# Local attention with scores computed once, probabilities turned on TensorE, and values taken per query

## What was changed

- The second set of scores, the split and turn of the maxima, and the constants for them go.
- The scores with the queries on the partitions stay in PSUM. VectorE reduces each of the six score banks of a sequence to row maxima and multiplies these by minus the inverse norm of the query. ScalarE then takes the exponential of each head's scores (128 queries by 128 or 192 keys) with a scale per query (the inverse norm of q) and a bias per query.
- So q is no longer multiplied by its inverse norm (only k is), and the factor 8 is folded into the rotation table of k.
- TensorE turns the probabilities in three 128x128 blocks per head; ScalarE copies the 384 columns of a head out of PSUM; the value matmul takes them as weights, with v (64 features and a column of ones) moving, so that its result has the queries on the partitions. The copy and the turn of the values go, and VectorE divides straight from PSUM.
- The two score units of the second tile, the turns of q and k, the maxima, exponentials and copies are put in a new order, and some PSUM banks are others.

```diff
@@ -80,8 +80,9 @@
     for tile in range(TPB):
         r = slice(128 * tile, 128 * tile + 128)
         for qk, s in ((0, sc[r]), (1, 1 / sc[r])):
-            rot[:, tile, qk, 0] = np.cos(ang[r]) * s
-            rot[:, tile, qk, 1] = np.sin(ang[r]) * s * sign
+            times = QK_SCALE if qk else 1.0
+            rot[:, tile, qk, 0] = np.cos(ang[r]) * s * times
+            rot[:, tile, qk, 1] = np.sin(ang[r]) * s * sign * times
     c[:, C_ROT:] = rot.reshape(128, -1)
 
     k = np.zeros((128, K_ALL), np.float32)
@@ -90,14 +91,6 @@
 
     key = np.arange(WIN + 128)[None, :] - WIN
     k[:, K_MQ:K_MQ + 192] = np.where((key <= p) & (key >= p - WIN), 0, NEG)
-
-    q = np.arange(128 + WIN)[None, :]
-    k[:, K_MK:K_MK + 192] = np.where((p <= q) & (q <= p + WIN), 0, NEG)
-    k[:, K_MK + 192:K_MK + 320] = k[:, K_MK:K_MK + 128]
-    for h in range(LH):
-        for part in range(3):
-            for r in range(2):
-                k[64 * r + part * H + h, K_MAX + h * 128:K_MAX + h * 128 + 128] = -1
     return c, k
 
...
@@ -141,7 +134,11 @@
 
         run = (4, 6, 2)
 
-        mring = (0, 1, 4, 5)
+        mring = (0, 1, 4, 5, 0, 1)
+
+        lunits = [(0, 0, 4, 0), (0, 0, 4, 1), (1, 0, 2, 0), (1, 0, 2, 1), (1, 2, 2, 0), (1, 2, 2, 1)]
+        exps_after = (4, 8, 10, 12, 14, 16)
+        tbank = (6, 7, 4, 5)
 
         def cols(b):
@@ -196,6 +193,11 @@
         mxT = sb("mxT", [128, TOK], BF16)
         PT = sb("PT", [128, 4, 2, N])
         oraw = sb("oraw", [128, 2, 512])
+        probs_first = PT[:, 0:2].rearrange("p a b n -> p (a b n)").rearrange("p (h k) -> p h k", h=LH)
+        probs_second = PT[:, 2:4].rearrange("p a b n -> p (a b n)").rearrange("p (h k) -> p h k", h=LH // 2)
+        ptx = sb("ptx", [128, 2, 384])
+        probs_T = [oraw[:, :, :].rearrange("p r n -> p (r n)")[:, 384 * n:384 * n + 384] for n in range(2)] \
+            + [ptx[:, n, :] for n in range(2)]
         osum = oraw[:, :, :].rearrange("p r n -> p (r n)").rearrange("p (t n) -> p t n", t=T)
         rsum = sb("rsum", [128, T, H])
...
@@ -874,7 +876,14 @@
 
                         def turned(m):
 
-                            pe.wait_ge(s_l_scaled, of(s_l_scaled, l * 2 * T + m + 1))
+                            if m % 2:
+                                pe.wait_ge(s_l_scaled, of(s_l_scaled, l * T + m // 2 + 1))
+                            else:
+                                pe.wait_ge(s_l_rotated, of(s_l_rotated, l * 2 * T + m + 1))
+                            if m in (4, 6):
+                                pe.wait_ge(s_l_probs_out, of(s_l_probs_out, l * NB * LH + 6))
+                            if m in (5, 7):
+                                pe.wait_ge(s_l_probs_out, of(s_l_probs_out, l * NB * LH + 8))
                             if m < 3:
                                 pe.wait_ge(s_l_projection_out, of(s_l_projection_out, l * 3 * T + m + 7))
                             for p in range(4):
@@ -882,80 +891,63 @@
                                           qk_c[:, m, 2 * p:2 * p + 2, :].rearrange("p h d -> p (h d)"), ident)
                             last.then_inc(s_l_turned, 1)
 
-                        def scores_for_max(bb):
-
-                            pe.wait_ge(s_l_turned_out, of(s_l_turned_out, l * 2 * T + 4 * bb + 4))
-                            n = NSB // NB * bb
-                            for t, per in ((0, 4), (1, 2)):
-                                w, q0 = 128 + WIN * t, N * bb + 128 * t
-                                for p0 in range(0, LH // 2, per):
-                                    if n >= 4:
-                                        pe.wait_ge(s_l_max, of(s_l_max, l * NSB + n - 2))
-                                    o = [bank[mring[(n + e) % 4]] for e in range(2)]
-                                    for e in range(2):
-                                        mm(o[e][:, 0:w * per], identb, cb[:, K_MQ + WIN * (1 - t):K_MQ + 192]
-                                           .unsqueeze(1).to_broadcast([128, per, w]), start=True, stop=False, skip_group_check=True)
-                                    for j in range(per):
-                                        for e in range(2):
-                                            r = slice(64 * e, 64 * e + 64)
-                                            last = mm(o[e][:, w * j:w * j + w], lq[r, p0 + j, q0:q0 + 128],
-                                                      lkT[r, p0 + j, q0 - WIN * t:q0 + 128],
-                                                      start=False, stop=j == per - 1, skip_group_check=True)
-                                            if j == per - 1:
-                                                last.then_inc(s_l_scores, 1)
-                                    n += 2
-
-
-                        def score_B(g):
-                            bb, p = g // (LH // 2), g % (LH // 2)
-                            b0 = N * bb
-                            if g >= 1:
-                                pe.wait_ge(s_l_exp, of(s_l_exp, l * NB * LH + 2 * g - 1))
-                            o = [bank[5 + (2 * g + e) % 3] for e in range(2)]
+                        def scores_B(bb, n):
+
+                            t, p0, per, _ = lunits[n]
+                            w, q0 = 128 + WIN * t, N * bb + 128 * t
+                            pe.wait_ge(s_l_turned_out, of(s_l_turned_out, l * 2 * T + 4 * bb + 2 * t + 2))
+                            if n >= 4:
+                                pe.wait_ge(s_l_exp, of(s_l_exp, l * 2 * NB * LH + 16 * bb + exps_after[n - 3]))
+                            elif bb:
+                                pe.wait_ge(s_l_exp, of(s_l_exp, l * 2 * NB * LH + 16))
+                                if n >= 2:
+                                    pe.wait_ge(s_l_probs_out, of(s_l_probs_out, l * NB * LH + LH))
+                            o = [bank[mring[n + e]] for e in range(2)]
                             for e in range(2):
-                                mm(o[e][:, 0:320], identb, cb[:, K_MK:K_MK + 320], start=True, stop=False, skip_group_check=True)
-                            for kt in range(2):
-                                w, k0 = 192 - 64 * kt, b0 + 128 * kt
-                                for e in range(2):
-                                    r, m = slice(64 * e, 64 * e + 3 * H), K_MAX + 128 * (2 * p + e)
-                                    mm(o[e][:, 192 * kt:192 * kt + w], cb[r, m:m + 128], mxT[r, k0:k0 + w],
-                                       start=False, stop=False, skip_group_check=True)
-                            for kt in range(2):
-                                w, k0 = 192 - 64 * kt, b0 + 128 * kt
+                                mm(o[e][:, 0:w * per], identb, cb[:, K_MQ + WIN * (1 - t):K_MQ + 192]
+                                   .unsqueeze(1).to_broadcast([128, per, w]), start=True, stop=False, skip_group_check=True)
+                            for j in range(per):
                                 for e in range(2):
                                     r = slice(64 * e, 64 * e + 64)
-                                    last = mm(o[e][:, 192 * kt:192 * kt + w], lkT[r, p, k0:k0 + 128], lq[r, p, k0:k0 + w],
-                                              start=False, stop=kt == 1, skip_group_check=True)
-                                    if kt == 1:
-                                        last.then_inc(s_l_scores_less_max, 1)
+                                    last = mm(o[e][:, w * j:w * j + w], lq[r, p0 + j, q0:q0 + 128],
+                                              lkT[r, p0 + j, q0 - WIN * t:q0 + 128],
+                                              start=False, stop=j == per - 1, skip_group_check=True)
+                                    if j == per - 1:
+                                        last.then_inc(s_l_scores, 1)
+
+                        def probs_turned(g):
+
+                            bb, p = g // (LH // 2), g % (LH // 2)
+                            pe.wait_ge(s_l_exp, of(s_l_exp, l * 2 * NB * LH + 16 * bb + (12 if p < 2 else 16)))
+                            if p == 0 and bb == 0:
+                                pe.wait_ge(s_l_projection_out, of(s_l_projection_out, (l + 1) * 3 * T - 1))
+                            if p == 0 and bb == 1:
+                                pe.wait_ge(s_l_heads_out, of(s_l_heads_out, l * T + TPB))
+                            if p >= 2:
+                                pe.wait_ge(s_l_probs_out, of(s_l_probs_out, l * NB * LH + 2 * g - 2))
+                            for e in range(2):
+                                h, o = 2 * p + e, bank[tbank[(2 * p + e) % 4]]
+                                tr(o[:, 0:128], probs_first[:, h, :], ident)
+                                for c in range(2):
+                                    last = tr(o[:, 128 + 128 * c:256 + 128 * c],
+                                              probs_second[:, h % 4, 128 * c:128 * c + 128], ident)
```

(231 more changed lines are left out.)

1 line of the change is left out of this document (added).

## The program it belongs to

```python
QK_SCALE, WINDOW, HEADS, DIM_HEAD, DEPTH = 8.0, 64, 8, 64, 2      # local layers run on (2, 1024, 128)

def _layer(x, wqkv, qs, ksc, wo, lg, lb, w1, b1, w2, b2):
    h = shift_token(x)
    q, k, v = jnp.split(h @ wqkv, 3, axis=-1)          # then 8 heads of 64
    q = l2norm(q) * qs
    k = l2norm(k) * ksc
    q, k = rotary_xpos(q, k)
    o = local_attention(q, k, v)
    x = x + o @ wo
    h = layernorm(shift_token(x)) * lg + lb
    a, g = jnp.split(h @ w1 + b1, 2, axis=-1)
    return x + (a * jax.nn.gelu(g, approximate=False)) @ w2 + b2

def local_attention(q, k, v):      # windows of 64 queries; keys of this window and the one before it
    ...
    sim = jnp.einsum('bhwid,bhwjd->bhwij', bq * QK_SCALE, bk)
    mask = (i < j) | (i > j + WINDOW) | (j == -1)
    attn = jax.nn.softmax(jnp.where(mask, -jnp.finfo(sim.dtype).max, sim), axis=-1)
    out = jnp.einsum('bhwij,bhwjd->bhwid', attn, bv)

x = x + jnp.tanh(g_xattn[0]) * _L0_xattn_ref(_layernorm(x), ctx_1024, ctx_1024, ...)      # 16 heads of 8
x = x + jnp.tanh(g_ffn[0]) * _L0_ffn_ref(_layernorm(x), ...)                             # two local layers
x = x + jnp.tanh(g_xattn[1]) * _L1_xattn_ref(_layernorm(x), ctx_1024, ctx_1024, ...)     # causal linear attention
x = x + jnp.tanh(g_ffn[1]) * _L1_ffn_ref(_layernorm(x), ...)                             # 32 experts, top 8
```

## The kernel as it stood

| | |
|---|---|
| median of 3 runs | 1315.09 us (1313.0 to 1315.59) |
| the profiled execution | 1314.08 us, span 1312.3 us |
| TensorE matmul (PE) busy | 1045.0 us, 80% of the span, 6500 instructions |
| VectorE (DVE) busy | 765.8 us, 58%, 1569 instructions |
| ScalarE (ACT) busy | 545.9 us, 42%, 1060 instructions |
| GpSimd (POOL) busy | 228.1 us, 17%, 248 instructions |
| granted TensorE clock, mean | 0.894 of full speed |
| chain that ended last | PE 62%, DVE 24%, ACT 8%, issue 4%, DMA 1% |

### One profiled run, no edit

How to read it: one execution, slowest core, us unless ns; L and a number is a source line. 1 busy time by engine, 2 the same in 40 slices (tenths; PEclk the granted TensorE clock), 3 DMA queues, 4 the chain that set the end, 5 groups by cost and what they waited for, 6 DMA issues and landing times.

```text
span 1312.3 us, 17245 instructions
## 1 busy us (share of the span) xinstructions
PE 1045.0 (80%) x6500; PEld 619.3 (47%) x6500; DVE 765.8 (58%) x1569; ACT 545.9 (42%) x1060; POOL 228.1 (17%) x248
## 2 busy tenths in 40 slices
PE   3877878866996888885799688777679878788788
PEld 3444646544342564653444356554434336556332
DVE  3646374365765737446585564745467564663566
ACT  3363454433443455433254436433325344634222
POOL 3013041220001305022000321312100041322100
PEclk9598989885997998987699799898779989998889
DMA  9020000001121000000012000000101200000021
GB/s 244 21 34 1 1 0 1 1 0 35 50 54 36 1 1 0 1 1 20 23 50 53 28 1 0 2 0 0 35 24 51 42 8 1 0 1 1 0 83 56
DMA packets 60866, 31.68 MB, mean 24 GB/s; under 512 B 38189, under 2 KB 51184, under 8 KB 60784
## 3 DMA queue, kind: packets, MB, share of 16 engines
q1 hardware_dynamic: 59684, 30.42, 8.6%
q10 hardware_dynamic: 972, 0.16, 0.1%
q0 software_dynamic: 128, 0.01, 0.0%
HBM read 28.02 MB, written 2.36 MB: 23 GB/s over the span
## 4 chain that ended last, share of the span: by engine, by line
PE 62%; DVE 24%; ACT 8%; issue 4%; DMA 1%; ACTq 0%; POOL 0%; DVEq 0%; SPq 0%
PE bank L843 5%; PE bank L1113 4%; PE bank L941 4%; PE bank L1106 4%; PE bank L1117 3%; PE bank L1012 3%; PE bank L901 3%; PE bank L927 3%; PE bank L766 2%; PE bank L972 2%; PE bank L631 2%; PE bank L723 2%; PE bank L942 2%; PE bank L751 2%; DVE mx L1721 2%
## 5 line engine op out<-in xcount | busy, mean ns | idle before, releaser
L573 POOL TENSOR_TENSOR arena<-arena,rot 128x256 f32<-128x256 f32 x64 | 51.0, 797 | 611.7 <-ACT arena L1309 611.7
L843 PE MATMUL bank<-w_qkv,hT 128*128 128x512 f32 x192 | 104.0, 688 | 24.4 <-DVE hT L1618 21.8
L1912 DVE SCALAR_TENSOR_TENSOR arena<-bank,vcol,wb 128x512 f32<-128x512 f32 x64 | 48.1, 751 | 87.2 <-ACT arena L1434 59.8
L1261 ACT ACTIVATE PT<-bank 128x512 f32<-128x512 f32 x128 | 69.5, 595 | 64.6 <-PE bank L751 64.3
L1592 DVE TENSOR_REDUCE mx<-bank 128x2 f32<-128x512 f32 x128 | 81.9, 684 | 13.4 <-PE bank L723 13.3
L1434 ACT ACTIVATE arena<-bank,vhalf 128x512 f32<-128x512 f32 (+1 forms) x68 | 46.7, 687 | 101.7 <-PE bank L1106 101.6
L1113 PE MATMUL bank<-nT,w_u 128*128 128x512 f32 x128 | 75.4, 673 | 4.5 <-DVE arena L1926 4.5
L1721 DVE TENSOR_REDUCE mx<-bank 128x2 f32<-128x384 f32 (+1 forms) x96 | 53.3, 597 | 41.7 <-PE bank L901 41.7
L1309 ACT ACTIVATE arena<-bank 128x512 f32<-128x512 f32 x64 | 37.9, 593 | 94.1 <-PE bank L843 94.0
L843 PEld LDWEIGHTS bank<-w_qkv,hT 128*128 128x128 f32 x192 | 40.8, 222 | 74.8 <-issue 54.8
L1366 ACT ACTIVATE PT<-bank 128x320 f32<-128x320 f32 x128 | 48.8, 433 | 64.9 <-PE bank L927 64.9
(11 more groups left out here) (229 smaller groups left out, 2226.1 us busy)
## 6 DMA issues: line engine op xcount, KB each, us to landing
wb<-w_dram SPq DMA_DIRECT2D x128, 128.0 KB, 2.9
w_qkv<-in_L_ffn_wqkv SPq DMA_DIRECT2D x2, 768.0 KB
x_tok<-in_x SPq DMA_DIRECT2D x4, 256.0 KB, 3.1
c_tok<-in_ctx SPq DMA_DIRECT2D x4, 256.0 KB, 3.8
order_dram<-att SPq DMA_DIRECT2D x16, 64.0 KB, 4.1
x_tok<-order_dram SPq DMA_DIRECT2D x8, 128.0 KB, 2.1
out<-o_out SPq DMA_DIRECT2D x4, 256.0 KB, 2.3
w<-in_L_ffn_w SPq DMA_DIRECT2D x2, 341.0 KB
```

Of the source, the lines that this page charges most:

```text
L573: nc.gpsimd.tensor_tensor(qk_s[:, m, :, 0:h2], qk[:, m, :, h2:LD], tab[:, :, 0:h2].to_broadcast([128, LH, h2]), ALU.mult)
L843: mm(bank[proj[n % 6]][:, :], hT[:, :, :].rearrange("p b n -> p (b n)")[:, 128 * t:128 * t + 128], w_qkv[:, l, INNER * part:INNER * part + ...
L1261: A(PT[:, n % 4, :, :].rearrange("p a b -> p (a b)"), bank[5 + n % 2][:, :], ACT.Exp, scale=float(DH) ** -0.5).then_inc(s_a_exp, 1)
```

## On the chip

The kernel now needs 0.98% more time.

The changed kernel took 1326.67 us in the median of four runs (1324.87 to 1330.1) against 1314.18 us: a ratio of 1.0098 (95% interval 1.0074 to 1.0122), 12.5 us slower. The forecast was 60 us faster, so 71.7 us lie between the forecast and the measured time.

A forecast was written before the change was run, and what follows sets the result against it. TensorE was taken to bound the kernel where the change acts; its saving of 9 to 10 us per layer, less about 2, left 7.5, over eight layers 60 us: 1315 - 60 = 1255 us, between 1225 and 1292.

The forecast's parts named there:

- shorten TensorE's work by 9 to 10 us a layer: Local layers: 19.3 us of chain and a little more goes, about 10.5 us of transposes and value matmuls comes.
- the price and number of the value matmuls: Local layers: 48 value matmuls of 65 columns per layer, each at a transpose's 0.11 us.
- The exponentials: ScalarE, local layers: 32 exponentials per layer, estimated at 274 ns for 128 columns and 327 ns for 192.
- the way to the other side: Gaps cost TensorE its clock and ScalarE's short instructions and handovers 10 us more per layer: about 1335 us; slower, chance 0.09.
- All the removed work: Around one local layer: second scores and values, 39.4% of 49 us, 19.3 us of chain; turning values back a little more.
- the copies of 384 columns: ScalarE, local layers: 16 copies per layer at an estimated 486 ns, replacing 8 copies of 592 ns.
- the two terms by which the forecast weighed TensorE and ScalarE: Per local layer: TensorE saves some 9 to 10 us; ScalarE's exponentials and copies make 17.4 us, 5 us more.
- the 2 us a layer that the forecast took back for handovers: Local layers: maxima, exponentials, transposes, copies and values follow one another, rotations between maxima; about 2 us back, leaving 7.5.

## Review

### Why the forecast was wrong

**The main cause.** The change was to shorten TensorE's work by 9 to 10 us a layer, and it shortened it by nothing: TensorE was busy 19.8 us in the first sequence of a layer before and 20.0 us after, at nearly the same clock. (In the second it was busy 19.2 us before and 23.2 us after, in part because it ran at a lower clock.) The new value matmuls ate the saving. They take up to 1.93 us for two heads, some 15 us a layer, where the forecast had 5.2. With these matmuls alone given bf16 operands, so that each is one instruction instead of two, the kernel took 1293.3 us instead of 1326.7, against 1314.2 before: faster instead of slower. That is 33.4 of the 71.7 us between the forecast and the measured time, the largest share that one edit showed. The exponentials and the clock, below, are the others that were priced, and what each of them alone won in the median is also more than the 12.5 us by which the changed kernel is slower.

**The step that failed: the price and number of the value matmuls.** The forecast counted 48 value matmuls a layer at the price of a transpose, 0.11 us, 5.2 us in all. The price of one instruction was nearly right for two of the three matmuls of a head, but the count was too low by a factor of two. A float32 matmul of this kernel is two instructions, while a transpose of the same shape is one. The page before had shown it:

```profile
L941 PE MATMUL bank<-PT,lv 128*65 128x192 f32 x256 | 65.4, 337 | 5.5 <-ACT PT L1366 5.5
```

That line of the kernel is called twice in each of 64 steps, 128 times, and stands there 256 times. So 96 instructions a layer came, not 48. Before the change the two instructions of a call moved 192 or 128 columns past 65 columns of weights, 0.16 and 0.11 us each (from one start to the next); afterwards they move 65 columns past 128 columns of weights, and still take 0.11 us. Turning the roles round moved about half the columns or fewer, saved no time on an instruction, and took three matmuls for a head instead of two. The trace bears out that the weights set the spacing: where a group of value matmuls follows transposes, its second instruction mostly starts 57 to 60 ns after the first, and the later ones, each with 128 columns of weights to load, 112 ns apart. The Trainium skill (TensorE: Matmul & The Clock Gate, "LDWEIGHTS (loading the stationary operand)") says that a load takes time by its columns of weights; its formula gives an estimate of 107 ns for 128 columns. The 112 ns from start to start agrees for float32. With the same 128 columns in bf16 two instructions were 38 ns apart here, so there the measurement differs from the formula and decides.

**A smaller part of the same step: half the rows.** The third value matmul of a head contracts over 64 rows. It was taken for no dearer than the others. The two instructions of such a matmul took 0.36 us against 0.22, and so did the two of the full matmul behind it. With that matmul alone run over all 128 rows the kernel took 1302.0 us, 24.7 us less.

**The exponentials.** The forecast estimated 274 and 327 ns for 128 and 192 columns from older shapes that have a constant scale and no bias, 9.6 us of exponentials a layer. With a scale and a bias per query they followed one another at 0.36 and 0.44 us, 12.8 us, 3.2 us more a layer. With a constant scale and no bias, which is no softmax, 128 columns took 0.19 us. That kernel took 1309.6 us in the median, 17.1 us less, but two of its six runs took 1325 us at a lower clock. The Trainium skill (ScalarE: Activation LUTs, "What ACT_TABLE_LOAD costs") gives about 93 ns for each operand that is read per partition; the durations of 476 ns with both and 305 ns with neither, 171 ns apart, agree.

**The clock.** The forecast put the lower clock at nothing in its sum and named it only as part of the way to the other side. It came: in the second turn the first score matmuls of the second sequence took 2.06 us where the same matmuls took 1.14 before, and over the program TensorE spent 369 us at the lower clock, 1.2 GHz, instead of 280. Two turns of one execution, with the same instructions, differed by 0.31 us for each us at the lower clock; at that price the 89 us more are an estimate of 28 us. The clock fell after a stretch in which TensorE was busy nearly throughout. The 11.4 us ahead of the fall and the stretch after it in the changed kernel, and the same 11.4 us in the kernel before (the clock is the third number from the end of each line):

```profile
443.00:454.40 11.40, 10.47 (x75) 9.05 (x74) 8.02 (x18) 6.22 (x17) 3.79 (x5) 1.00 0.01 1
454.50:461.20 6.70, 5.86 (x30) 4.00 (x29) 2.16 (x6) 1.69 (x5) 0.00 (x0) 0.50 0.00 1
```

```profile
443.00:454.40 11.40, 10.72 (x105) 9.16 (x104) 8.07 (x19) 6.31 (x16) 2.57 (x2) 1.00 0.01 1
```

Before the change this window had 10.72 us of busy TensorE, hardly more, and the clock stayed at 1.00 after it. What ran there differs: value matmuls of 65 columns and transposes instead of scores and value matmuls of 192 and 128. Which of this brought the lower clock was not shown. Idle matmuls of 448 columns, put ahead of the values and into TensorE's waits, raised the clock from 0.861 to 0.879 in the profiled execution and took the kernel to 1310.4 us, 16.3 us less. So the price of the clock is shown, and its cause is not. The Trainium skill (TensorE: Matmul & The Clock Gate, "What's actually happening") says that the clock follows the engine's recent activity; that more work ended sooner here agrees.

**What was right.** All the removed work went (the second scores, the split maxima, the turned values), the copies of 384 columns took 488 to 496 ns where 486 was estimated, and the path answers to the two terms by which the forecast weighed TensorE and ScalarE. With values in bf16 and one exponential for each bank of scores (with a constant scale and no bias), both terms below what the forecast had put down, the kernel took 1271.3 us, 42 us under the kernel before (0.9679, 0.9662 to 0.9696). The way to the other side gave about 1335 us, near the measured time, but by other sizes: it wanted 10 us more a layer from ScalarE's instructions and handovers, and the exponentials gave 3.2 us, while the value matmuls were not in it.

**What stays open.** The forecast was 1255 us, and those two edits did not reach it. The rest, 16 us, was not divided between the clock (0.855 in that kernel), the order of the work and the 2 us a layer that the forecast took back for handovers; idle matmuls in that kernel were not tried. The prices of single edits overlap and are no sum. In the changed kernel the second sequence has a wait of about 3 us in which TensorE stands until ScalarE, after eight exponentials, has copied out the turned q and k of the second tile. The kernel before has no such wait there, so the new order of the work may have its part in what the second sequences lost; what that wait alone costs was not measured. The 7.3 us a turn won ahead of the scores are read from the two traces, and which edit won them was not tested.

### What to carry to other kernels

Before trading moved columns against weights, count instructions: compare the count of a line in the profile with the number of calls, and price the new form, in float32 as here, by the larger of its moved columns and its columns of weights (192 moved took 0.16 us, 128 of either 0.11). Price a ScalarE instruction by a row that has the same operands, not only the same length. And when the kinds of matmuls change, look whether the clock holds, even where the busy share stays; an estimate of its price is to be had from stretches of the same trace, with the same instructions, that ran at either clock.

### What the runs showed of the hardware

- A float32 matmul over 64 rows between matmuls over 128 rows cost more than a full one: 0.36 us for its two instructions and for the two of the matmul behind it against 0.22, and 24.7 us over the program.
- A float32 matmul stood in the trace as two instructions, a float32 transpose as one. With 128 columns of weights and 65 moved columns the instructions were 112 ns apart, in bf16 38 ns.
- A stretch in which TensorE was busy 10.47 of 11.40 us was followed by the lower clock; idle matmuls made the program 16.3 us faster.
- Of two turns of one execution with the same instructions, one took 8.8 us longer with 28.4 us more at the lower clock, 0.31 us for each.
- A scale and a bias per partition added 171 ns to the duration of an exponential of 128 columns and 0.17 us to its spacing (5.8 against 3.0 us for 16).
